# Two Gelu stages of a fused attention and feed-forward block move to other steps, beside blocks of twelve matmuls

**Trace summary.** How to read it: one execution, slowest core, us unless ns; L and a number is a source line. 1 busy time by engine, 2 the same in 40 slices (tenths; PEclk the granted TensorE clock), 3 DMA queues, 4 the chain that set the end, 5 groups by cost and what they waited for, 6 DMA issues and landing times. The chain is left out here.

```text
span 1501.9 us, 25494 instructions
## 1 busy us (share of the span) xinstructions
PE 1397.6 (93%) x7474; PEld 711.6 (47%) x7474; DVE 1136.5 (76%) x1967; ACT 985.7 (66%) x1654; POOL 489.5 (33%) x617
## 2 busy tenths in 40 slices
PE   7999999999999999999999999999999999999774
PEld 4444444544445454444445454444545444444453
DVE  4868778787978788787978878797878868784431
ACT  0655667677676767777677767767776767767332
POOL 2112224233333423333433423433342333332223
PEclk9999999999999999999999999999999999999988
DMA  5020202112120312112020211212031211200000
GB/s 133 16 54 15 57 17 50 24 40 37 32 39 14 60 18 48 30 36 37 17 53 15 57 22 41 34 35 34 14 60 18 50 29 30 39 21 12 11 0 14
DMA packets 54325, 51.17 MB, mean 34 GB/s; under 512 B 10232, under 2 KB 36216, under 8 KB 54264
## 3 DMA queue, kind: packets, MB, share of 16 engines
q1 hardware_dynamic: 54272, 50.50, 17.7%
HBM read 11.61 MB, written 4.19 MB: 11 GB/s over the span
## 5 line engine op out<-in xcount | busy, mean ns | idle before, releaser
L830 DVE TENSOR_REDUCE maxes<-s_ps 128x2 f32<-128x1024 f32 x506 | 615.2, 1216 | 215.4 <-PE s_ps L539 214.8
L669 ACT ACTIVATE probs<-sT_ps 128x512 f32<-128x512 f32 x1024 | 555.7, 597 | 313.9 <-PE sT_ps L520 312.1
L520 PE MATMUL sT_ps<-q_rows,k_rows 26*128 26x512 f32 x1024 | 277.8, 499 | 10.6 <-ACT probs L669 8.8
L552 PE MATMUL o_ps<-probs,v_cols 128*16 128x512 f32 x2048 | 274.3, 608 | 6.1 <-DVE o_group L708 6.0
L539 PE MATMUL s_ps<-k_rows,q_rows 24*128 24x512 f32 x1012 | 255.1, 500 | 14.6 <-DVE maxes L830 9.9
L520 PEld LDWEIGHTS sT_ps<-q_rows,k_rows 26*128 26x128 f32 x1024 | 103.5, 183 | 334.1 <-issue 201.2
L420 PE MATMUL fill_ps<-hid_a,h1T 128*128 128x512 f32 x768 | 227.1, 422 | 22.7 <-DVE hid_a L714 14.3
L420 PE MATMUL fill_ps<-hid_a,h2T 128*128 128x512 f32 x768 | 229.4, 417 | 4.9 <-ACT pre L579 4.7
L420 PEld LDWEIGHTS fill_ps<-hid_a,h1T 128*128 128x128 f32 x768 | 133.3, 191 | 85.7 <-issue 33.0
L420 PEld LDWEIGHTS fill_ps<-hid_a,h2T 128*128 128x128 f32 x768 | 132.7, 190 | 51.0 <-issue 21.6
L579 ACT ACTIVATE pre<-fill_ps,sh 128x512 f32<-128x512 f32 x128 | 88.0, 688 | 96.5 <-PE fill_ps L420 95.1
(11 more groups left out here) (102 smaller groups left out, 1653.7 us busy)
## 6 DMA issues: line engine op xcount, KB each, us to landing
q_rows<-q_split SPq DMA_DIRECT2D x256, 48.0 KB
k_rows<-k_split SPq DMA_DIRECT2D x256, 48.0 KB
o_chan<-o_group SPq DMA_DIRECT2D x256, 32.0 KB
x_in<-in_L_attn_x SPq DMA_DIRECT2D x16, 256.0 KB, 2.9
x_res<-in_L_attn_x SPq DMA_DIRECT2D x16, 256.0 KB, 3.3
out_x<-y_out SPq DMA_DIRECT2D x16, 256.0 KB, 3.2
q_rows<-max_rows SPq DMA_DIRECT2D x128, 8.0 KB
gated<-in_L_ffn_h_w SPq DMA_DIRECT2D x1, 1024.0 KB, 8.2
```

The source lines that it names most:

```text
L520: nc.tensor.matmul(sT_ps[:, sT_bank(u), :], k_rows[strip, g, P * kt:P * kt + P], q_rows[strip, g, :], start=True, stop=True).then_inc(sT_d ...
L552: last = nc.tensor.matmul(o_ps[32 * i:32 * i + 2 * D, :], v_cols[:, kt, 4 * g + i, :], probs[:, t % 2, i, :], start=(kt == 0), stop=(kt == 3))
L669: nc.scalar.activation(probs[:, t % 2, i, :], sT_ps[:, sT_bank(u), :], ACT.Exp, scale=SCALE).then_inc(exp_done, 1)
L830: nc.vector.reduce_max(maxes[:, g % 2, qt, i:i + 2], banks, AX.X).then_inc(max_done, 1)
```

**Starting point.**

| | before |
|---|---|
| median of 3 runs | 1505.39 us |
| profiled execution: own time / span in the trace | 1503.74 us / 1501.9 us |
| TensorE matmul busy | 1397.6 us (93%) |
| VectorE busy | 1136.5 us (76%) |
| ScalarE busy | 985.7 us (66%) |
| GpSimd busy | 489.5 us (33%) |
| granted TensorE clock, mean | 0.977 |

**Task.**

```python
def attn(x):                                   # x: 16 x 512 x 128
    q, k, v = split_heads(x @ qkv_w + qkv_b)   # 16 heads of 8
    a = softmax(q @ k.T * 8 ** -0.5)
    return merge_heads(a @ v) @ proj_w + proj_b

def ffn(x):                                    # hidden width 512
    h = silu(x @ w1.T * w1_s) * (x @ w2.T * w2_s)
    h = gelu(h @ h1.T * h1_s)
    h = gelu(h @ h2.T * h2_s)
    return h @ w3.T * w3_s

x = x + layernorm(attn(layernorm(x)))
x = x + layernorm(ffn(layernorm(x)))
```

**Change tried.** The Gelu of the second layer moves from step 34 to step 51, that of the first layer from step 0 to step 63, where it is split around the emptying of `h1_3`; each stands beside a block whose twelve matmuls run in one step (`h1_1`, `h1_3`, and the last projection `w3` in step 0). The gate and up products move from steps 35 to 42 to the pairs 36/37, 38/39, 40/41 and 44/45, and the ones that follow them on ScalarE and VectorE with them. The first hidden layer starts at step 47, not 44. The six unread matmuls of step 3 go, and three of the six of step 34. The second layer is emptied into a tile of its own, `pre2`, and the first Gelu writes `gated`.

```diff
     [("w3", -3, "act", 0), ...
...
+    + [(f"{n}{o}", -1, e, bank) for o in range(HC - 1) for n, e, bank in (("gate", "act", 1), ("up", "dve", 0))]
+    + [("max3", 0, "act", 1), ("gate3", -1, "act", 1), ("up3", -1, "dve", 0), ("h1_0", -1, "act", 0), ("h1_1", -1, "act", 1),
+       ("max0", 1, "act", 1), ("h1_2", -1, "act", 0), ("h1_3", -1, "act", 1)]
...
+GATES = {36: 0, 38: 1, 40: 2, 44: 3}
-H1_STEPS = [(0, 44, 4), (1, 48, 4), (2, 52, 8), (3, 60, 4)]
+H1_STEPS = [(0, 47, 4), (1, 51, 1), (2, 54, 8), (3, 62, 1)]
...
TensorE, fill(b, u):
-                    stay_busy(b, "up0", 6)
-                if 35 <= u < 43 and valid(b - 1):
-                    o = (u - 35) // 2
+                    stay_busy(b, "up0", 3)
+                if u // 2 * 2 in GATES and valid(b - 1):
+                    o = GATES[u // 2 * 2]
                     wait(pe, x2T_split, b)
-                    name, w = (("up", w2T), ("gate", w1T))[u % 2]
+                    name, w = (("gate", w1T), ("up", w2T))[u % 2]
...
-                if u < 4 and valid(b - 3):
-                    if u == 0:
-                        begin(b, "w3")
...
-                if u == 3 and valid(b - 2):
-                    stay_busy(b, "h2_0", 6)
+                if u == 0 and valid(b - 3):
+                    begin(b, "w3")
+                    for half in (0, 1):
+                        wait(pe, last_lo_done, 2 * (b - 3) + 1 + half)
...
ScalarE, other(b, u):
-                if u == 0 and valid(b - 2):
...
-                    gelu(fill_count(b - 1, "h1_3", "act"))
...
-                if u == 34 and valid(b - 2):
-
-                    gelu(fill_count(b, "h2_3", "act"))
...
+                if u == 51 and valid(b - 2):
...
+                    for half in (0, 1):
+                        gelu(fill_count(b, "h2_3", "act"), acts, pre2, half)
...
+                if u == 63 and valid(b - 1):
+
+                    gelu(fill_count(b, "h1_1", "act"), gated, pre, 0)
+                    empty_h1(b, 3)
+                    gelu(fill_count(b, "h1_3", "act"), gated, pre, 1)
...
VectorE, other(b, u):
-                if valid(b - 1) and 36 <= u <= 42 and u % 2 == 0:
-                    o = (u - 36) // 2
+                if valid(b - 1) and u - 2 in GATES:
+                    o = GATES[u - 2]
                     dve.wait_ge(fill_done, fill_count(b, f"up{o}"))
                     dve.wait_ge(emptied["act"], fill_count(b, f"gate{o}", "act"))
                     nc.vector.scalar_tensor_tensor(out=gated[:, o, :], in0=fill_ps[:, bank_of(f"up{o}"), :], scalar=s2_half[:, o:o + 1],
                                                    in1=pre[:, o, :], op0=ALU.mult, op1=ALU.mult).then_inc(emptied["dve"], 1)
-                if valid(b - 1) and 38 <= u <= 44 and u % 2 == 0:
-
-                    o = (u - 38) // 2
+                if valid(b - 1) and u - 4 in GATES:
+
+                    o = GATES[u - 4]
```

More of the change, by code:

```diff
@@ L31 @@
 FILLS = (
-    [("w3", -3, "act", 1), ("w3T", -3, "dve", 1), ("h2_0", -2, "act", 0), ("xT", 1, "act", 1), ("max1", 0, "act", 1),
+    [("w3", -3, "act", 0), ("w3T", -3, "dve", 1), ("h2_0", -2, "act", 0), ("xT", 1, "act", 1), ("max1", 0, "act", 1),
      ("h2_1", -2, "act", 0), ("q", 1, "act", 1), ("proj", -1, "act", 1), ("projT", -1, "dve", 1), ("h2_2", -2, "act", 0),
      ("k", 1, "act", 1), ("max2", 0, "act", 1), ("h2_3", -2, "act", 0), ("x2T", -1, "act", 0), ("v", 1, "dve", 1)]
-    + [(f"{n}{o}", -1, e, bank) for o in range(HC) for n, e, bank in (("gate", "act", 1), ("up", "dve", 0))]
-    + [("max3", 0, "act", 1), ("h1_0", -1, "act", 0), ("h1_1", -1, "act", 0), ("max0", 1, "act", 1),
-       ("h1_2", -1, "act", 0), ("h1_3", -1, "act", 0)]
+    + [(f"{n}{o}", -1, e, bank) for o in range(HC - 1) for n, e, bank in (("gate", "act", 1), ("up", "dve", 0))]
+    + [("max3", 0, "act", 1), ("gate3", -1, "act", 1), ("up3", -1, "dve", 0), ("h1_0", -1, "act", 0), ("h1_1", -1, "act", 1),
+       ("max0", 1, "act", 1), ("h1_2", -1, "act", 0), ("h1_3", -1, "act", 1)]
 )
+GATES = {36: 0, 38: 1, 40: 2, 44: 3}
 H2_STEPS = [(0, 4, 4), (1, 8, 4), (2, 12, 8), (3, 20, 10)]
-H1_STEPS = [(0, 44, 4), (1, 48, 4), (2, 52, 8), (3, 60, 4)]
-MAX_TURNED = {10: 1, 26: 2, 43: 3, 58: 4}
+H1_STEPS = [(0, 47, 4), (1, 51, 1), (2, 54, 8), (3, 62, 1)]
+MAX_TURNED = {10: 1, 26: 2, 42: 3, 58: 4}
 ORDER = [f[0] for f in FILLS]
@@ L121, in build @@
         pre = sb("pre", [P, HC, N])
+        pre2 = sb("pre2", [P, HC, N])
         gated = sb("gated", [P, HC, N])
@@ L487, in fill @@
                     split_product(begin(b, f"{name}{o}"), [(lambda u: w[:, u, 0, P * o:P * o + P], lambda v: x2T[:, v, :])]).then_inc(fill_done, 1)
[L488 to L491, removed]
+                if any(c[1] <= u < c[1] + c[2] for c in H1_STEPS) and valid(b - 1):
+                    if 47 <= u < 50:
+                        wait(pe, hid_lo_pool, 5 * (b - 1) + u - 46)
+                    if u == 50:
@@ L504, in fill @@
-                if u == 3 and valid(b - 2):
-                    stay_busy(b, "h2_0", 6)
+                if u == 0 and valid(b - 3):
+                    begin(b, "w3")
+                    for half in (0, 1):
+                        wait(pe, last_lo_done, 2 * (b - 3) + 1 + half)
+                        last = split_product(fill_ps[:, bank_of("w3"), :], [(lambda u, k=k: w3T[:, u, 0, P * k:P * k + P],
+                                                                             lambda v, k=k: hid_b[:, v, k, :]) for k in range(HC)],
+                                             (half, 2))
+                    last.then_inc(fill_done, 1)
@@ L579, in empty, with gelu, empty_h1 @@
                 nc.scalar.activation(dst, src, ACT.Identity, **kw).then_inc(emptied["act"], 1)
-            def gelu(last):
+            def gelu(last, dst, src, half):
                 act.wait_ge(emptied["act"], last)
-                for half in (slice(0, 2), slice(2, 4)):
-                    nc.scalar.activation(acts[:, half, :], pre[:, half, :], ACT.Gelu).then_inc(gelu_done, 1)
+                part = slice(2 * half, 2 * half + 2)
+                nc.scalar.activation(dst[:, part, :], src[:, part, :], ACT.Gelu).then_inc(gelu_done, 1)
+            def empty_h1(b, o):
+                empty(b, f"h1_{o}", pre[:, o, :], scale=sh1[:, o:o + 1])
             def empty_h2(b, o):
-                empty(b, f"h2_{o}", pre[:, o, :], scale=sh2[:, o:o + 1])
+                empty(b, f"h2_{o}", pre2[:, o, :], scale=sh2[:, o:o + 1])
             def empty_maxima(b, g):
@@ L601, in other @@
                     nc.scalar.activation(dst[:, 0, k, :], fill_ps[:, 0, :], ACT.Identity).then_inc(w_hi, 1)
-                if u == 0 and valid(b - 2):
-                    if valid(b - 3):
-                        wait(act, last_lo_done, 2 * (b - 2))
-                    gelu(fill_count(b - 1, "h1_3", "act"))
                 if u == 3 and valid(b - 3):
@@ L610, in other @@
                 if u == 7 and valid(b - 2):
+                    if valid(b - 3):
+                        wait(act, gelu_done, 4 * (b - 2))
                     empty_h2(b, 0)
@@ L636, in other @@
                     empty(b, "x2T", turned[:])
-                if u == 34 and valid(b - 2):
-                    gelu(fill_count(b, "h2_3", "act"))
[L640 to L643, removed]
+                if u - 1 in GATES and valid(b - 1):
+                    o = GATES[u - 1]
+                    if o == 0 and valid(b - 2):
+                        wait(act, gelu_done, 4 * (b - 2) + 2)
                     empty(b, f"gate{o}", pre[:, o, :], scale=s1[:, o:o + 1])
-                if u in (37, 39, 41, 43) and valid(b - 1):
-                    o = (u - 37) // 2
+                if u - 3 in GATES and valid(b - 1):
+                    o = GATES[u - 3]
                     act.wait_ge(emptied["act"], fill_count(b, f"gate{o}", "act"))
@@ L650, in other @@
                     nc.scalar.activation(pre[:, o, :], pre[:, o, :], ACT.Tanh, scale=0.5).then_inc(tanh_done, 1)
[L651 to L658, removed]
+                if u == 51 and valid(b - 2):
+                    if valid(b - 3):
+                        wait(act, last_lo_done, 2 * (b - 2))
+                    for half in (0, 1):
+                        gelu(fill_count(b, "h2_3", "act"), acts, pre2, half)
+                if u in (52, 53) and valid(b - 1):
+                    empty_h1(b, u - 52)
+                if u in (54, 56) and valid(b - 2):
+                    half = (u - 54) // 2
+                    wait(act, gelu_done, 4 * (b - 2) + 3 + half)
+                    nc.scalar.activation(hid_b[:, 0, 2 * half:2 * half + 2, :], acts[:, 2 * half:2 * half + 2, :],
+                                         ACT.Identity).then_inc(last_hi_done, 1)
+                if u == 62 and valid(b - 1):
+                    empty_h1(b, 2)
+                if u == 63 and valid(b - 1):
+                    gelu(fill_count(b, "h1_1", "act"), gated, pre, 0)
+                    empty_h1(b, 3)
```

(16 more changed lines are left out.)

**Predicted.** TensorE, 93% busy, was taken as the bound, with VectorE setting the pace in steps 36 to 47. Gains against waits left 2 to 4 us more in some 15 iterations, 40 us taken: 1545 us, range 1500 to 1582 us.

**Outcome.** The kernel now needs 10.7% more time.

The kernel after takes 1665.2 us (median of 4 runs, 1659.9 to 1666.7), the one before 1503.2 us in the same comparison: a ratio of 1.1065, with a 95% interval of 1.1039 to 1.1091. The forecast was 1545 us in a range of 1500 to 1582 us.

The account below looks back on a forecast made before the run.

Parts of the forecast that it names:

- The transfer stays where it is: Step 34 and the copy of o_group: the queued transfer stays near 675.9 us, so up0 is emptied only at about 678.8 us.
- Waits for a bank: Steps 36 to 50: TensorE waits about 1.3 us at up1 and up2, 2 at h1_0; step 50's low part 0.8 late.
- The scores of step 48 move: Followed half tile by half tile, the scores that stood at 691.04 us come near 694.5 us.
- The rest of the iteration about cancels: From those scores to step 4: three more matmuls than before but fewer waits, about cancelling.
- Nine unread matmuls less: TensorE, each iteration: nine unread matmuls removed, worth about 2.3 us at 1.60 and 1.52 us for six.
- The way to the other side: Transfer lands as much earlier as TensorE, VectorE makes up bank waits: near 1480 us; chance 0.13 for faster by over 0.5%.

**Why the prediction was wrong in size and right in direction.**

The forecast was slower, by about 40 us, and it became 162 us. The main cause is the one named in it: the up products up0 to up3 share one bank of `fill_ps`, and VectorE empties each behind the next maximum, in the half tile in which TensorE already wants the bank, and up0 behind a copy of o_group that waits for a transfer as well. With the up products emptied one step earlier and ahead of that copy, and nothing else changed, the kernel took 1559.8 us instead of 1665.2: 105 of the 162 us are this, with the lower clock behind these waits included.

Two steps of the forecast failed: it priced every matmul at full clock, and it let the rest of an iteration cancel, with no price for the second Gelu at step 51. It had 3.5 us more by step 48 and nothing after; measured were 6.2 us by step 48, and 12.6 us in a whole iteration.

- *The transfer stays where it is, so the shorter filler at step 34 brings nothing.* Right. Steps 34 to 36 became 1.8 us shorter, and the copy's wait for the transfer grew from 0.93 to 3.80 us. Up0 was forecast to be empty 7.5 us after the first issue of the transfer (678.8 against 671.35 us); it was 7.5 us (748.89 against 741.35 us).
- *Waits for a bank of about 1.3 us at up1 and up2, 2 us at the first hidden layer (h1_0), and 0.8 us for the low part of its input at step 50.* Right within 0.7 us at three of the four: 1.15, 2.69 and 0.50 us in the iteration read. At up1 the late maximum and the late copy added up to 5.28 us. With the transfer made early the wait was 1.92 us, and with the emptying moved ahead of the copy it was nil. The forecast's 1.3 us left out the copy there, but its time line did not: up0 empty at 678.8 us already put up1 about 5 us behind the matmuls in front of it.
- *The scores of step 48 move from 691.04 to 694.5 us, so 3.5 us more.* Here the clock was missing. Measured from the issue of the transfer these scores came 25.9 us after it (767.24 against 741.35 us), where the kernel before had 19.7: 6.2 us more. The sum priced every instruction at full clock. In the kernel after the granted clock was 1.00 up to the wait at up1, 0.62 over the 8.8 us from its start, and 0.66 around the wait at h1_0; 0.6 is a mixture of the two levels, 2.4 and 1.2 GHz. With unread matmuls in the waits at up1, up2 and h1_0, which left the waits as long as they were, the clock stayed at 1.00, the scores came 22.8 us after the issue, 3.1 us more than before, and the kernel took 1628.2 us. So with the clock held the forecast of 3.5 us was good, and the other 3.1 us by step 48 were the half clock (3.7 us over all of steps 36 to 50). The Trainium skill says in "TensorE: Matmul & The Clock Gate", section "What's actually happening", that the array is clocked by how busy it has been, at 1.2 or 2.4 GHz. The trace agrees in kind: each fall that was read stands behind waits. But the length of a wait alone did not decide: with the transfer made early the clock fell behind 1.92 us and held behind 2.38 us.
- *The rest of the iteration about cancels.* It did not: 12.6 us in all less 6.2 leave about 6.4 us. Most of it lies in steps 50 to 56, which take 4.6 us more. The forecast had counted the matmuls right (three more from step 48 to step 4 of the next iteration; six more of them in steps 50 to 56, about 1.5 us), but it put the second Gelu at step 51 at nothing, without a reason. The score tile of step 55 waited 1.89 us for an Exp, with half clock behind it (1.91 us for eight products, not 1.05). With the Gelu back at step 34, on top of the earlier emptying, the kernel took 1537.2 us instead of 1559.8, so the place cost 23 us; 0.93 us of that wait stayed, in an iteration in which ScalarE stood idle for 5.24 us during a block of fifteen matmuls without a score tile. That the block causes it is argued, not shown.
- *Nine unread matmuls less are worth 2.3 us.* They are gone, and up to step 36 an iteration is 3.1 us shorter, where the three matmuls of a product that moved behind step 36 make up the other 0.8 us. But three of the nine had stood in step 34, and what they freed went into the copy's wait for the transfer, 2.9 us longer than before. The six of step 3 were not needed for the clock: from 784 to 844 us, which holds that place, the granted clock of the kernel after was 1.00.
- *The way to the other side, at 1480 us* had the transfer land as much earlier as TensorE does. It didn't: its first issue came 3.9 us after the scores of step 34 began (741.35 against 737.42 us), where the kernel before had 3.5. Even where the queue was reordered so that it went out first (1622.5 us alone, 1581.9 us with the up products emptied early), k_rows came late in its stead, and TensorE waited up to 3.27 us for it.

In the sum, from the iterations read: 8.7 us more idle time of TensorE, some 5.5 us of lower clock, less 2.3 us of matmuls, make the 11.9 us by which that iteration is longer. TensorE's busy time alone would mislead here: it rose from 82.3 to 85.5 us with nine matmuls fewer. "Trainium Kernel Development and Optimization" of the Trainium skill says under "Performance Expectations" that matmul busy time is a bad metric for the distance to the roofline. The page's reason is pipelining; this case has another, the clock.

Open: with both corrections the kernel still takes 35 us more than the one before (1537.2 against 1502.4 us in that comparison). Its trace has waits of 1.54 and 0.48 us at steps 38 and 39 behind the second Gelu, 1.04 us at h1_0, 1.21 us for the low part of step 50 and 0.93 us at step 55 in an iteration, but no run took these away one by one. Where the first Gelu stands was not tried on its own; steps 56 to 64, where it went, take 1.3 us more with three matmuls more.

**What to carry to other kernels.**

When a block is moved to another step, look at who frees what it writes, and in which place of that engine's own queue: an emptying that stands behind the next unit's work is late by that work, whatever the engine's share of busy time. Before counting the gain of a removed filler, find the event behind it that doesn't move, here a transfer deep in an ordered queue. Price a new wait of TensorE twice where its trace shows the clock falling after such waits: once as idle time, and once as slower matmuls behind it, and take the second as a range, since the clock doesn't fall every time. And before two schedules are compared stretch by stretch, count the matmuls in each stretch.

**What the runs showed of the hardware.**

- The clock answers to waits of a few microseconds inside a kernel that is over 85% busy. The kernel before held 1.00 over the whole iteration read. In the kernel after it fell to half behind single waits of 5.28 and 2.69 us, so that the eight products behind the first took 1.91 us instead of 1.05.
- The length of the last wait doesn't settle whether the clock falls. In one kernel the same wait of 1.89 us was followed by eight products in 1.05 us in one iteration and in 1.91 us in the next; in another the clock fell behind 1.92 us and held behind 2.38 us. Two waits of 0.65 and 0.3 us at steps 22 and 23, which all these kernels have, were followed by full clock in some iterations and by half clock in others, in the kernel before as well.
- 39 unread matmuls an iteration, put into three waits, kept the clock at 1.00 in steps 36 to 50 and made the kernel 37 us faster.
- The lower clock shows on TensorE alone: the maximum on VectorE took 1216 ns on average in the kernels before and after, the Exp on ScalarE 597 and 598 ns, while a product with v took 681 ns on average instead of 608.
- The DMA queue issues in order and four of these transfers take about 2.9 us to issue. With the four of o_group put first, it stood 3.6 us with nothing issued before them, and TensorE waited 3.27 us for what stood behind.
